# Gated delta-rule mixer: the reads of a join move to ScalarE, a clear to GpSimd, and the loads of the inverse are split and reordered

**Trace summary.** The page is one execution under the profiler, slowest core; times in us unless marked ns, Lnnn a source line. Parts: engine busy times, 40 slices in busy tenths (PEclk is TensorE's granted clock), DMA queues, the critical chain, the costliest instruction groups (busy, mean ns, idle before and its releaser), DMA issues. The chain is left out here.

```text
span 3730.2 us, 55041 instructions
## 1 busy us (share of the span) xinstructions
PE 2572.3 (69%) x19408; PEld 1939.0 (52%) x19408; DVE 2120.3 (57%) x5059; ACT 1246.5 (33%) x2983; POOL 885.4 (24%) x646
## 2 busy tenths in 40 slices
PE   3688887984478889888888764543544777645445
PEld 2566665873356667666677553332333555522222
DVE  0677773323488888888888862651224665522222
ACT  0233432211456566565565631000111222212111
POOL 0111100001133332232323320663005234021221
PEclk9899998995789999899999887667996787766667
DMA  5100001002111122111221112112442111000000
GB/s 180 32 11 13 12 7 52 24 21 87 64 38 43 42 62 56 41 43 42 55 63 41 38 42 67 47 25 71 138 132 53 28 40 40 0 20 10 5 10 10
DMA packets 276090, 168.44 MB, mean 45 GB/s; under 512 B 186259, under 2 KB 252102, under 8 KB 275512
## 3 DMA queue, kind: packets, MB, share of 16 engines
q1 hardware_dynamic: 245125, 131.81, 12.9%
q0 software_dynamic: 26112, 25.03, 2.6%
q10 hardware_dynamic: 4608, 8.39, 0.6%
HBM read 99.15 MB, written 73.45 MB: 46 GB/s over the span
## 5 line engine op out<-in xcount | busy, mean ns | idle before, releaser
L1113 POOL TENSOR_TENSOR qd<-decay,qm 114x456 f32<-114x456 f32 x128 | 145.4, 1157 | 645.5 <-DVE qm L1206 488.6
L1527 PE MATMUL d_ps<-d_xT,w_qkv 128*128 128x228 f32 x1024 | 234.4, 388 | 46.8 <-DVE qmask L1321 28.3
L1527 PEld LDWEIGHTS d_ps<-d_xT,w_qkv 128*128 128x128 f32 x1024 | 215.5, 212 | 79.1 <-issue 42.6
L1174 DVE TENSOR_TENSOR elim_tmp<-ue 128x30 f32<-128x30 f32 (+14 forms) x480 | 179.2, 373 | 13.8
L451 PE MATMUL t_ps<-xT,w_qk 128*128 128x154 f32 x1024 | 152.9, 302 | 40.4 <-DVE qk L311 31.0
L1176 DVE TENSOR_TENSOR ue<-ue,elim_tmp 128x30 f32<-128x30 f32 (+14 forms) x480 | 170.4, 355 | 16.5
L1248 DVE SCALAR_TENSOR_TENSOR y_v<-raw,taps,y_v 128x228 f32<-128x228 f32 x384 | 166.5, 505 | 8.7 <-ACT y_v L1378 8.4
L1515 PE MATMUL d_ps<-gl,after 114*114 114x456 f32 x256 | 139.7, 666 | 41.5 <-DVE sz L1261 41.5
L451 PEld LDWEIGHTS t_ps<-xT,w_qk 128*128 128x128 f32 x1024 | 138.7, 192 | 51.9 <-DVE qk L311 38.2
L2066 POOL DMA_INDIRECT s_eo<-rows_y,s_row x128 | 146.4, 1143 | 55.7 <-issue 55.7
L1777 POOL DMA_INDIRECT rows_x<-r_xn,slot x128 | 144.5, 1129 | 60.3 <-issue 60.3
(11 more groups left out here) (337 smaller groups left out, 5751.8 us busy)
## 6 DMA issues: line engine op xcount, KB each, us to landing
rows_x<-zero_row SPq DMA_DIRECT2D x4, 2048.0 KB, 17.4
ue<-blocks_n SPq DMA_DIRECT2D x16, 512.0 KB, 4.9
blocks_u<-ue SPq DMA_DIRECT2D x16, 512.0 KB, 2.6
blocks_v<-on SPq DMA_DIRECT2D x16, 512.0 KB, 2.7
e_x<-rows_x SPq DMA_DIRECT2D x32, 256.0 KB, 2.6
e_gu<-L_ffn_w_gate_up SPq DMA_DIRECT2D x32, 256.0 KB, 3.4
rows_y<-e_y ACTq DMA_DIRECT2D x32, 256.0 KB, 3.7
blocks_n<-nt SPq DMA_DIRECT2D x96, 64.0 KB
```

Of the source, the lines that this page charges most:

```text
L1113: pool.tensor_tensor(qd[p.par][s][:, hs(u), :].rearrange("p (a o b) t -> p a o b t", o=2, b=2)[:, :, o], e[o][:, :, :].rearrange("p (a b) ...
L1174: ch(dve.tensor_tensor(part, ue[:, j, j + 1:].unsqueeze(1).to_broadcast([128, j, BW - 1 - j]), ue[:, 0:j, j:j + 1].to_broadcast([128, j, B ...
L1527: last = pe.matmul(ps[:, f % 2, (t % 2) * W:(t % 2 + 1) * W], w_qkv[:, k, t * 128:(t + 1) * 128], xT[:, k, :], start=(k == 0), stop=(k == ...
```

**Timings so far.**

| what | value |
|---|---|
| median of three runs | 3728.73 us (3727.46 to 3732.45) |
| profiled execution | 3731.9 us, span 3730.2 us |
| PE busy | 2572.3 us (69%) |
| DVE (VectorE) busy | 2120.3 us (57%) |
| ACT (ScalarE) busy | 1246.5 us (33%) |
| POOL (GpSimd) busy | 885.4 us (24%) |

**Computes.**

```python
def step(Sst, inp):
    q_t, k_t, v_t, g_t, b_t = inp
    Sst = Sst * jnp.exp(g_t)[..., None, None]
    kv = jnp.einsum('bhkv,bhk->bhv', Sst, k_t)
    delta = (v_t - kv) * b_t[..., None]
    Sst = Sst + k_t[..., None] * delta[..., None, :]
    o = jnp.einsum('bhkv,bhk->bhv', Sst, q_t)
    return (Sst, o)
...
h_ = o * jax.nn.silu(z)
var = jnp.mean(h_ * h_, axis=-1, keepdims=True)
h_ = h_ * jax.lax.rsqrt(var + EPS) * norm_weight
return h_.reshape(b, s, VAL_DIM) @ W_out.T
```

**Change tried.** The reads of the first join move from VectorE to ScalarE, between the first taps of the first and the second group of the convolution. The clear of the corner of `x` moves from VectorE to GpSimd. The eight loads of the inverse's diagonal blocks are split: the four of the odd blocks, for which the second join waits, are issued ahead of the loads of `x`, with a semaphore of their own; the four of the even blocks come last, and the solve waits for them.

```diff
 (SyncE)
                         sp.dma_start(vd.rearrange("s h q i c -> (s h q) (i c)"), uet[:, :]).then_inc(vd_out, 16)
+                        sp.wait_ge(ud_out, r.n * 16 + 16)
+                        sp.sem_inc(sp_gate, 1)
+                        need(sp, t_mm, r.n * 8)
+                        for s in range(2):
+                            for q, rows, w in blocks[1::2]:
+                                sp.dma_start(ut[s][rows, :, rows], ud[s, :, q, 0:w, 0:w].rearrange("h c i -> c h i")).then_inc(ut_odd_in, 16)
                         sp.wait_ge(vd_out, r.n * 16 + 16)
...
                                 sp.dma_start(x[s][rows, :, o:o + BW], vd[s, :, o // 16].rearrange("h i c -> i h c")).then_inc(u_in, 16)
-                        sp.wait_ge(ud_out, r.n * 16 + 16)
-                        sp.sem_inc(sp_gate, 1)
-                        need(sp, t_mm, r.n * 8)
                         for s in range(2):
-                            for q, rows, w in blocks:
+                            for q, rows, w in blocks[0::2]:
                                 sp.dma_start(ut[s][rows, :, rows], ud[s, :, q, 0:w, 0:w].rearrange("h c i -> c h i")).then_inc(ut_in, 16)
 (GpSimd)
+                def clear_gap(r, p, a):
+
+                    if a:
+                        pool.wait_ge(qd_r, p.n * 8 + 8)
+                        pool.sem_inc(pool_gate, 1)
...
+                    rows, _, o = JOINS[1]
+                    for s in range(2):
+                        pool.wait_ge(zz_mm, r.n * 4 + 2 * s + 2)
+                        pool.sem_inc(pool_gate, 1)
+                        pool.memset(x[s][rows, :, o:o + BW], 0.0).then_inc(x_gap, 1)
...
+                    if z:
+                        clear_gap(p.shift(-1), p, a)
                     if a:
                         mask_blocks(p)
 (VectorE)
-                def join_read(r):
-                    for m, (s, g) in enumerate(CHAINS):
-                        dve.wait_ge(zz_mm, r.n * 4 + m + 1)
-                        need(dve, ww_mm, r.n * 4 - 3 + m)
-                        for _, rows, _ in JOINS:
-                            last = dve.tensor_copy(zs[s][rows, hs(g), :], ps[rows, XBANK[m], 0:256].rearrange("p (h c) -> p h c", h=8))
-                        last.then_inc(zs_r, 1)
-                    for s in range(2):
-                        rows, _, o = JOINS[1]
-                        dve.memset(x[s][rows, :, o:o + BW], 0.0).then_inc(x_gap, 1)
...
-                    if z:
-                        join_read(r)
                     if proj:
                         conv(nxt, 0)
 (ScalarE)
+                def join_read(r):
+                    for m, (s, g) in enumerate(CHAINS):
+                        act.wait_ge(zz_mm, r.n * 4 + m + 1)
+                        need(act, ww_mm, r.n * 4 - 3 + m)
+                        for _, rows, _ in JOINS:
+                            last = act.copy(zs[s][rows, hs(g), :], ps[rows, XBANK[m], 0:256].rearrange("p (h c) -> p h c", h=8))
+                        last.then_inc(zs_r, 1)
...
                         first_tap(nxt, 0)
+                    if z:
+                        join_read(r)
+                    if proj:
                         first_tap(nxt, 1)
 (TensorE)
                         if m == 0:
-                            pe.wait_ge(ut_in, r.n * 128 + 128)
+                            pe.wait_ge(ut_odd_in, r.n * 64 + 64)
                         pe.wait_ge(zs_r, r.n * 4 + m + 1)
...
                             if q == 0:
+                                if m == 0:
+                                    pe.wait_ge(ut_in, r.n * 64 + 64)
                                 pe.wait_ge(wr_r, r.n * 4 + m + 1)
```

More of the change, by code:

```diff
@@ L981, in delta_net @@
          o_mm, og_r, osq_r, ms_r, rms_r, on_r, ot_mm, oT_r, wo_mm, h_r, d_dve, pe_gate, pool_gate, sp_gate, x_clear,
-         uet_r, vd_out, u_in, zz_mm, zs_r, ww_mm, wr_r, x_gap) = (
+         ut_odd_in, uet_r, vd_out, u_in, zz_mm, zs_r, ww_mm, wr_r, x_gap) = (
             c.sem("d_" + s) for s in (
@@ L988, in delta_net @@
                 "ms_ready", "rms_ready", "on_ready", "ot_mm", "oT_ready", "wo_mm", "h_ready", "dve", "pe_gate", "pool_gate", "sp_gate", "x_cleared",
-                "inverse_turned", "turned_out", "turned_in", "join1_mm", "join1_ready", "join2_mm", "join2_ready", "x_gap_cleared"))
+                "inverse_odd_in", "inverse_turned", "turned_out", "turned_in", "join1_mm", "join1_ready", "join2_mm", "join2_ready", "x_gap_cleared"))
         h_in = [c.sem(f"d_h_in{s}") for s in range(2)]
@@ L1122, in clear_x @@
                     pool.memset(x[s][:, :, :], 0.0).then_inc(x_clear, 1)
+                def clear_gap(r, p, a):
+                    if a:
+                        pool.wait_ge(qd_r, p.n * 8 + 8)
+                        pool.sem_inc(pool_gate, 1)
+                    pool.wait_ge(x_clear, r.n * 2 + 2)
+                    pool.sem_inc(pool_gate, 1)
+                    need(pool, rms_r, r.n * 2)
+                    pool.sem_inc(pool_gate, 1)
+                    rows, _, o = JOINS[1]
+                    for s in range(2):
+                        pool.wait_ge(zz_mm, r.n * 4 + 2 * s + 2)
+                        pool.sem_inc(pool_gate, 1)
+                        pool.memset(x[s][rows, :, o:o + BW], 0.0).then_inc(x_gap, 1)
+                    pool.wait_ge(x_gap, r.n * 2 + 2)
+                    pool.sem_inc(pool_gate, 1)
                 def gate_power(r, s):
```

**Predicted.** The chain through TensorE and ScalarE to the convolution's third group was taken as the bound. Fourteen iterations come to about nothing, the last two save 2 us each, together 4 us less: 3725 us, range 3707 to 3742 us.

**Outcome.** New time over old: 1.006, so slower.

The changed kernel is slower: 3756.09 us median (3745.64 to 3758.5) against 3728.73 us before, a recorded ratio of 1.006, 95% interval 1.0043 to 1.0078 (the two medians alone give 1.0073). The forecast was 3725 us, with 3742 us as the upper end of its range.

The account below looks back on a forecast made before the run.

Parts of the forecast that it names:

- The chain through TensorE and ScalarE ends last, VectorE gives its gain back as idle time ahead of the third group: Last third of each iteration: convolution's third group awaits ScalarE's tap; first two groups' gain, some 3 us, becomes VectorE idle time.
- The second join no longer waits for its loads: At the second join, TensorE's wait of 3.51 us for the loads of the inverse ends.
- Eight copies cost ScalarE 2.6 us, so the solve starts 0.3 us later: ScalarE's nearly full stretch: 2.6 us scaled from two copies' 0.65 us; solve starts after 1557.8 us, before at 1557.50.
- The third group's tap starts about 0.3 us later: Middle iteration: ScalarE's first tap for the convolution's third group starts about 0.3 us later than 1562.34 us.
- its result waits for ScalarE: Between second join and solve: the join runs about 2.7 us earlier, but its result waits for ScalarE's copies.
- GpSimd's masks no longer stretch VectorE's third group: Masks may fall into VectorE's idle time, no longer stretching the third group's 5.51 us; worth an estimated 0.3 us.
- The last two iterations gain 2 us each: Last two of sixteen iterations, without convolution: the shorter wait for loads saves an estimated 2 us each.
- The slower side: late loads of the first join slide the chain: First join's loads land 1.5 us later, sliding the chain 1 us in fourteen iterations: about 3740 us; slower by over 0.2% 0.24.

**Why the prediction was wrong.**

The main cause: the join's copies fill ScalarE, TensorE waits for it ahead of the solve (3.18 us in a middle iteration), and the solve behind that wait runs at a lower granted clock: 0.69 and 0.67 in that iteration in place of 0.79 rising to 1.00 (1.00 is the upper level, 2.4 GHz, 0.50 the lower, 1.2 GHz), and on average over the fourteen iterations with a convolution 0.63 in place of 0.86. Adding products that keep TensorE busy in part of that wait, and changing nothing else, took the kernel from 3756.09 to 3729.81 us, even with the kernel before, although the solve started as late as without them. So the loss is the clock's; the late start by itself only uses up what the change saves elsewhere. With the copies back on VectorE and the rest of the change kept, the kernel took 3711.23 us. The Trainium skill, "TensorE: Matmul & The Clock Gate", section "What's actually happening", says that "the default state is throttled, and activity releases the throttle". The traces agree: 0.69 behind 3.10 us without a matmul, and 1.00 where added products filled the first part of that time.

Point by point, with the times of one middle iteration, counted from the start of the convolution's first tap on ScalarE, where nothing else is said:

- *The chain through TensorE and ScalarE ends last, VectorE gives its gain back as idle time ahead of the third group.* Right for the changed kernel, where VectorE starts the first group 3.17 us earlier and then waits 5.79 us. For the kernel before it was read from one iteration, with 0.89 us of idle time; in six of its fourteen iterations VectorE did not wait for that tap, and ended last itself.
- *The second join no longer waits for its loads.* Right: TensorE was idle 3.51 us ahead of it before, 0.17 us after, and it starts 2.47 us behind the first tap in place of 4.94. Its result then waits for ScalarE, as forecast.
- *Eight copies cost ScalarE 2.6 us, so the solve starts 0.3 us later.* Mis-sized: 3.04 us, and 0.89 us later. Against the average of the kernel before, the solve starts 2.36 us later (18.02 us in place of 15.66 behind VectorE's copy that turns the inverse): in the iteration from which the forecast was added up it started later than on average. The pair of copies of 0.65 us from which it was scaled held one of 32x256 elements (363 ns) and one of 32x144 (272 ns), and its merged row names only the first form; the join's eight are all of 256 elements (363 and 366 ns).
- *The third group's tap starts about 0.3 us later.* This is the step that failed: it started 2.04 us later (14.98 against 12.94 us behind the first tap), and on average over the fourteen iterations 3.57 us later. The sum carried the 4.14 us of the solve's first half over unchanged. It took 5.29 us here and 5.1 to 6.6 in the other iterations: of the 1.74 us by which the tap came later than forecast, 1.15 are the longer solve and 0.59 its later start. It was longer because the wait that left the second join did not vanish: it came back ahead of the solve (2.5 us of idle time there over the whole program before, 47.6 after), and the low clock with it. The forecast had written that wait down ("its result waits for ScalarE") and given it no price.
- *GpSimd's masks no longer stretch VectorE's third group.* Right in kind: the last two groups' operations take 455 ns in place of 505, and those 20.9 us are off VectorE. For the third group it buys nothing, as VectorE then waits 1.07 us for the fourth group's tap. It does save time in the iterations where the masks had fallen on the fourth group, which took 5.98 to 6.48 us in six of fourteen iterations before and takes 4.49 in all of them after.
- *The last two iterations gain 2 us each.* Wrong: in the last one the solve starts 0.08 us earlier; in the next to last one it does start 0.57 us earlier, 15.87 us behind the copy that turns the inverse in place of 16.44, but its first half takes 5.24 us in place of 3.76, at a granted clock of 0.69.
- *The slower side: late loads of the first join slide the chain.* The wrong mechanism: the first join did wait 0.83 us for its loads and started 0.89 us later, but ScalarE was still at its first taps and had no idle time ahead of the copies. With the loads back in the old order the kernel still took 3752.53 us.

What stays open: the gain of half a per cent with the copies on VectorE (3711.23 against 3728.73 us) belongs to the loads' new order and the clear on GpSimd together; neither was run alone.

**What to carry to other kernels.**

Before work moves to an engine that is busy 33% of the span, look at the stretch: ScalarE had hardly a gap between the first taps and the solve (3.36 of 3.50 us and 3.04 of 3.10 us busy in the two stretches ahead of it), and the moved copies, with everything behind them, came due on the chain that ends last. When one wait of TensorE is taken away, ask where it comes back, and what runs right behind it: here it came back ahead of the solve, whose first half took 5.29 us behind 3.18 us of idle time, 4.14 us where a similar wait stood ahead of the second join instead, and 3.77 us where no low clock fell on it. Look at more than one iteration before adding up a forecast: the solve of the one used here started 8.10 us behind the first tap, that of another 5.99. And look at the forms of a merged row before scaling a copy's time from it.

**What the runs showed of the hardware.**

- The same 2048 instructions of the solve took 153.8 us in the changed kernel, with TensorE idle ahead of them, and 125.7 us with 38.4 us of added products there; the kernel was 26.3 us faster with the added work than without.
- The clock's fall outlasted a short burst: in the changed kernel with the loads back in their old order, behind 3.30 us with hardly a matmul, 2.82 us of second join and another 1.30 us of idle time, the solve still began at 0.50, the lower level.
- In the kernel before, the second join's 128 small products took 2.21 us at a granted clock of 1.00 and 3.23 us at 0.60. In the changed kernel they took 3.35 us at 1.00, as they came in four portions behind ScalarE's copies: there the clock did not set their pace.
- The same copies of 256 elements from PSUM took on average 424 ns on VectorE and 364 ns on ScalarE. Moving them saved time for the copies and lost it for the kernel.
